# New step lists with 28 whole chunks, an early table load and fewer constant products in a two-layer cross-attention kernel

### Which function is being tuned?

```python
def layer0(x, enc, mask0, mask1):
    q, k, v = split(layernorm(x) @ w_qkv + b_qkv)
    x = x + attention(q, k, v, mask0) @ w_ao + b_ao
    q = layernorm(x) @ w_q + b_q
    k, v = split(enc @ w_kv + b_kv)
    x = x + attention(q, k, v, mask1) @ w_co + b_co
    return x + gelu(layernorm(x) @ w1 + b1) @ w2 + b2      # 512 -> 2048 -> 512

def layer1(x, enc, keys):
    q, k, v = layernorm(x) @ q_w + q_b, enc @ k_w + k_b, enc @ v_w + v_b
    x = x + attention(q, k, v, keys) @ cproj_w + cproj_b
    return x + gelu(layernorm(x) @ fc_w + fc_b) @ proj_w + proj_b
```

### What was edited?

All four step lists are new orders of nearly the same steps, some moved between ScalarE, VectorE and GpSimd. 28 chunks are whole instead of 33. Of the constant products, nine stay ahead of the list, and three instead of six are in it. x1 comes on SyncE's queue ahead of x0, and ScalarE's step xl.1 is gone. The context comes after the first ten weight chunks. ScalarE makes one Exp after it has issued the load of the column vectors. The lag by which the banks of F sums are held in the bank choice is 10 steps instead of 4.

```diff
 PE_ORDER = """
-Z.0.1.1 Z.0.1.0 D.4 D.5 Z.0.0.1 Z.0.0.0 D.0 D.1 D.2 D.3 q.0.1.3 q.0.1.2 q.0.0.2 q.0.0.3 q.0.0.0 K.0.2 K.0.1 K.0.0
-K.0.3 q.0.0.1 q.0.1.0 S.0.0 q.0.1.1 V.0.0.0 V.0.1.3 V.0.0.2 V.0.1.1 V.0.1.0 V.0.1.2 S.0.1 V.0.0.1 T.0.0.3 T.0.0.0
...
+Z.0.1.1 Z.0.1.0 D.100 Z.0.0.0 Z.0.0.1 D.102 D.103 q.0.0.1 q.0.0.3 q.0.0.2 q.0.0.0 K.0.1 K.0.0 K.0.3 K.0.2 V.0.0.1
+q.0.1.1 S.0.0 V.0.0.2 q.0.1.0 V.0.1.1 q.0.1.2 q.0.1.3 V.0.0.0 V.0.1.0 V.0.0.3 T.0.0.3 S.0.1 V.0.1.2 T.0.0.0 A.0.0.3
...
 ACT_ORDER = """
-xl.1 cl cw EZ.0.1.1 EZ.0.0.1 EZ.0.0.0 SH.0.1 rK.0.2 rK.0.1 rK.0.0 Eq.0.0.1 rK.0.3 Eq.0.1.1 rV.0.0 rV.0.3 X.0.0.0
...
+cl cw EZ.0.0.0 EZ.0.1.1 rK.0.1 Eq.0.0.1 rK.0.0 rK.0.3 rK.0.2 rV.0.1 EK.0.0 EK.0.1 rV.0.2 rV.0.0 rV.0.3 EH.3 X.0.0.3
...
 DVE_ORDER = """
-ST.0.1 ST.0.0 ZN.0.1 ZN.0.0 cw EZ.0.1.0 SH.0.0 EH.1 SL.0.0 SL.0.1 sK.0.2 sK.0.1 sK.0.0 sK.0.3 ms EK.0.0 EH.0 EK.0.1
...
+ST.0.1 ST.0.0 ZN.0.1 ZN.0.0 cw EZ.0.1.0 EZ.0.0.1 SH.0.1 SH.0.0 SL.0.1 SL.0.0 sK.0.1 sK.0.0 sK.0.3 sV.0.1 ms Eq.0.0.0
...
 WHOLE = """
-F.0.3 H.0.4 H.0.6 H.1.11 H.1.13 H.1.4 H.1.7 H.1.9 K.1.0 K.1.1 K.1.2 O.0.0 O.0.1 O.1.0 O.1.1 O.1.3 O.2.1 O.2.2 O.2.3
-Q.0.0 Q.0.1 Q.0.2 Q.0.3 Q.1.0 Q.1.1 Q.1.2 Q.1.3 Q.2.0 Q.2.1 Q.2.2 Q.2.3 V.0.1 V.0.2
+H.0.10 H.1.0 H.1.11 H.1.15 H.1.4 H.1.9 K.1.1 K.1.2 K.1.3 O.0.0 O.0.1 O.1.0 O.1.1 O.2.0 O.2.1 O.2.2 Q.0.0 Q.0.1 Q.0.2
+Q.0.3 Q.1.0 Q.1.1 Q.1.2 Q.1.3 Q.2.0 Q.2.1 Q.2.2 Q.2.3
 """
...
-BANK_LAG = {'S': 4, 'T': 0, 'G': 4}
-SP_FIRST = 'x0 w0 enc0 w1 w2 w3 w4 w5 w6 masks w7 w8 enc1 w9'
-SP_LATER = {22: 'row0', 24: 'row1', 29: 'row4', 44: 'row2', 79: 'row3'}
+BANK_LAG = {'S': 4, 'T': 0, 'G': 10}
+SP_FIRST = 'x1 x0 w0 w1 w2 w3 w4 w5 w6 w7 w8 w9 masks enc0 enc1'
+SP_LATER = {24: 'row0', 30: 'row1', 38: 'row2', 54: 'row4', 66: 'row3'}
...
             def load_columns(step):
                 act.dma_start(cols[:], a["cols"]).then_inc(cols_loaded, 16)
+
+                act.wait_ge(half_done, 1)
+                nc.scalar.activation(sums[:, 0, 0:1], minus_half[:], ACT.Exp).then_inc(table_in, 1)
+                act.wait_ge(table_in, 1)
```

More of the change, by code:

```diff
@@ L28 @@
 PE_ORDER = """
-Z.0.1.1 Z.0.1.0 D.4 D.5 Z.0.0.1 Z.0.0.0 D.0 D.1 D.2 D.3 q.0.1.3 q.0.1.2 q.0.0.2 q.0.0.3 q.0.0.0 K.0.2 K.0.1 K.0.0
-K.0.3 q.0.0.1 q.0.1.0 S.0.0 q.0.1.1 V.0.0.0 V.0.1.3 V.0.0.2 V.0.1.1 V.0.1.0 V.0.1.2 S.0.1 V.0.0.1 T.0.0.3 T.0.0.0
-V.0.0.3 K.1.2 T.0.0.2 T.0.0.1 A.0.0.3 A.0.0.0 K.1.1 A.0.0.1 A.0.0.2 T.0.1.2 O.0.0.1 O.0.0.0 T.0.1.1 T.0.1.3 T.0.1.0
-A.0.1.1 A.0.1.2 A.0.1.3 O.0.0.3 A.0.1.0 O.0.0.2 K.1.0 O.0.1.1 O.0.1.3 O.0.1.0 O.0.1.2 Z.1.0.0 Z.1.0.1 K.1.3 q.1.0.1
-q.1.0.0 q.1.0.3 q.1.0.2 Z.1.1.0 Z.1.1.1 S.1.0 V.1.0.0 q.1.1.2 q.1.1.1 q.1.1.0 q.1.1.3 V.1.0.2 V.1.0.1 V.1.0.3 S.1.1
@@ new lines @@
+K.1.3 K.1.1 T.0.0.1 T.0.0.2 V.0.1.3 A.0.0.1 A.0.0.0 A.0.0.2 K.1.2 O.0.0.1 O.0.0.0 T.0.1.0 T.0.1.1 T.0.1.3 O.0.0.2
+O.0.0.3 T.0.1.2 A.0.1.0 A.0.1.1 A.0.1.3 A.0.1.2 O.0.1.1 O.0.1.0 K.1.0 Z.1.0.1 Z.1.0.0 O.0.1.3 O.0.1.2 q.1.0.3
+q.1.0.2 q.1.0.0 q.1.0.1 V.1.1.0 Z.1.1.1 Z.1.1.0 S.1.0 V.1.0.1 q.1.1.0 q.1.1.1 q.1.1.2 q.1.1.3 V.1.0.2 T.1.0.0 S.1.1
+V.1.0.0 V.1.0.3 V.1.1.1 T.1.0.1 V.1.1.3 K.2.1 T.1.0.2 A.1.0.0 A.1.0.1 T.1.0.3 V.1.1.2 O.1.0.1 O.1.0.0 T.1.1.1
+A.1.0.3 A.1.0.2 T.1.1.0 T.1.1.3 T.1.1.2 A.1.1.1 A.1.1.0 A.1.1.3 A.1.1.2 O.1.0.3 O.1.0.2 O.1.1.0 O.1.1.1 O.1.1.2
@@ new lines @@
+O.1.1.3 K.2.0 Z.2.0.1 Z.2.0.0 K.2.3 Z.2.1.0 Z.2.1.1 K.2.2 H.0.10 H.0.9 H.0.4 H.0.14 H.0.2 H.0.13 H.0.6 H.0.0
+F.0.0.10 H.0.5 F.0.1.14 F.0.1.9 H.0.7 F.0.1.10 H.0.3 F.0.0.9 F.0.0.14 F.0.0.6 H.0.8 F.0.1.13 H.0.15 H.0.1 F.0.0.5
+F.0.1.6 H.0.11 F.0.1.7 F.0.0.13 F.0.1.2 F.0.1.5 F.0.0.4 F.0.0.2 F.0.0.7 F.0.1.4 F.0.1.0 H.0.12 F.0.0.11 F.0.0.0
+F.0.0.8 F.0.0.3 F.0.0.15 F.0.0.12 F.0.0.1 F.0.1.11 V.2.0.1 F.0.1.3 F.0.1.1 F.0.1.8 Z.3.0.0 Z.3.0.1 F.0.1.15 F.0.1.12
+q.2.0.1 q.2.0.0 q.2.0.3 q.2.0.2 Z.3.1.1 Z.3.1.0 S.2.0 V.2.0.3 q.2.1.3 q.2.1.2 q.2.1.0 q.2.1.1 V.2.0.0 S.2.1 T.2.0.0
@@ new lines @@
+V.2.0.2 V.2.1.2 T.2.0.3 V.2.1.1 V.2.1.0 T.2.0.2 V.2.1.3 T.2.0.1 A.2.0.0 A.2.0.3 A.2.0.2 A.2.0.1 O.2.0.2 O.2.0.0
+O.2.0.1 T.2.1.0 T.2.1.1 O.2.0.3 T.2.1.3 T.2.1.2 A.2.1.0 A.2.1.1 A.2.1.3 A.2.1.2 O.2.1.0 O.2.1.1 Z.4.0.1 Z.4.0.0
+O.2.1.3 O.2.1.2 h.1.0.4 h.1.0.9 h.1.0.0 h.1.0.11 Z.4.1.1 Z.4.1.0 h.1.0.15 h.1.1.4 h.1.1.9 h.1.1.0 H.1.2 H.1.12
+H.1.14 F.1.1.0 h.1.1.15 H.1.6 H.1.8 H.1.5 F.1.0.0 F.1.1.9 H.1.1 H.1.13 F.1.0.2 F.1.0.4 F.1.0.14 F.1.1.2 F.1.1.4
+F.1.1.14 F.1.0.9 H.1.10 F.1.0.12 F.1.1.12 H.1.7 F.1.1.6 F.1.0.6 H.1.3 F.1.1.15 h.1.1.11 F.1.0.15 F.1.1.13 F.1.1.3
@@ L48 @@
+F.1.0.13 F.1.0.7 F.1.1.1 F.1.1.8 F.1.0.10 F.1.0.3 F.1.0.1 F.1.1.10 F.1.1.7 F.1.1.11 F.1.1.5 F.1.0.8 F.1.0.11 F.1.0.5
 """
 ACT_ORDER = """
-xl.1 cl cw EZ.0.1.1 EZ.0.0.1 EZ.0.0.0 SH.0.1 rK.0.2 rK.0.1 rK.0.0 Eq.0.0.1 rK.0.3 Eq.0.1.1 rV.0.0 rV.0.3 X.0.0.0
-X.0.0.3 X.0.0.1 CV.0.1 X.0.0.2 CT.0.0.3 EH.2 rO.0.3 CV.0.0 X.0.1.2 CT.0.0.2 X.0.1.3 CT.0.0.1 X.0.1.1 X.0.1.0 rO.0.2
-CT.0.1.2 CT.0.1.1 CT.0.1.3 CT.0.1.0 rV.1.1 rK.1.3 CA.0.1.0 rK.2.1 rV.1.3 rV.1.0 EZ.1.0.1 rO.1.2 rV.1.2 Eq.1.0.0
-EK.1.1 rV.2.1 EZ.1.1.0 X.1.0.1 X.1.0.0 rK.2.3 Eq.1.1.1 X.1.0.2 CV.1.0 rH.0.2 X.1.0.3 CT.1.0.0 CT.1.0.2 CT.1.0.1
@@ new lines @@
+X.0.0.0 Eq.0.1.1 X.0.0.1 CT.0.0.3 CV.0.0 X.0.0.2 CT.0.0.0 rO.0.3 X.0.1.1 X.0.1.3 CT.0.0.1 X.0.1.0 rO.0.2 EH.2 EH.1
+CH.0.0.1 X.0.1.2 CV.0.1 rK.1.0 rV.1.1 rV.1.2 CT.0.1.3 CT.0.1.1 CT.0.1.2 CA.0.1.0 rV.1.3 rV.1.0 rK.2.1 EZ.1.0.0
+rO.1.3 EK.1.0 rK.2.0 rO.1.2 Eq.1.0.1 ZN.1.1 rK.2.2 EZ.1.1.0 EZ.1.1.1 X.1.0.0 X.1.0.1 Eq.1.1.1 X.1.0.3 CT.1.0.0
+X.1.0.2 X.1.1.2 CV.1.0 CT.1.0.1 X.1.1.1 X.1.1.0 X.1.1.3 CT.1.0.2 rH.0.9 rK.2.3 rH.0.4 CV.1.1 CH.1.0.1 CT.1.1.3
+CT.1.1.2 CA.1.1.1 rH.0.14 rH.0.2 rH.0.6 ZN.2.0 EZ.2.0.1 rH.0.13 rH.0.7 EK.2.0 EZ.2.1.1 rF.0.10 SH.2.1 rH.0.8 rH.0.3
@@ new lines @@
+GE.0.10 rF.0.9 rH.0.0 rH.0.5 rF.0.6 rF.0.14 EK.2.1 GE.0.14 rF.0.13 GE.0.9 HH.0.10 rH.0.11 GE.0.6 rF.0.2 GE.0.4
+rH.0.15 GE.0.5 GE.0.13 HH.0.6 GE.0.2 rF.0.7 rF.0.4 rF.0.8 rF.0.11 rH.0.1 rF.0.5 rH.0.12 GE.0.0 GE.0.7 rF.0.0 GE.0.3
+GE.0.8 rF.0.15 GE.0.11 rV.2.1 rF.0.12 GE.0.15 HH.0.15 HH.0.11 rV.2.3 rF.0.3 GE.0.1 rF.0.1 rV.2.2 GE.0.12 HH.0.1
+EZ.3.0.1 rO.2.3 rV.2.0 Eq.2.0.0 EZ.3.1.1 X.2.0.0 X.2.0.3 X.2.0.2 X.2.0.1 CV.2.0 CT.2.0.0 X.2.1.0 X.2.1.1 X.2.1.3
+rH.1.12 CH.2.0.1 X.2.1.2 CV.2.1 rF.1.0 CT.2.1.0 rH.1.8 rH.1.14 rH.1.2 CT.2.1.3 CT.2.1.2 CA.2.1.0 CH.2.1.1 EZ.4.0.0
@@ L64 @@
+rH.1.5 rF.1.9 EZ.4.1.1 rH.1.6 SH.4.1 GE.1.4 GE.1.9 HH.1.4 GE.1.0 rH.1.10 rF.1.4 GE.1.12 rH.1.1 rF.1.6 rF.1.14 GE.1.2
+GE.1.14 rH.1.3 rH.1.13 HH.1.9 rF.1.13 rF.1.15 rF.1.3 GE.1.6 GE.1.15 rF.1.2 rH.1.7 rF.1.11 GE.1.13 rF.1.12 rF.1.7
+rF.1.8 GE.1.1 GE.1.8 GE.1.5 HH.1.1 rF.1.10 HH.1.8 rF.1.1 rF.1.5 GE.1.3 GE.1.7 HH.1.7 GE.1.10 GE.1.11 HH.1.10
 """
 DVE_ORDER = """
-ST.0.1 ST.0.0 ZN.0.1 ZN.0.0 cw EZ.0.1.0 SH.0.0 EH.1 SL.0.0 SL.0.1 sK.0.2 sK.0.1 sK.0.0 sK.0.3 ms EK.0.0 EH.0 EK.0.1
-sV.0.0 Eq.0.0.0 sV.0.3 B.0.0.0 M.0.0.0 B.0.0.3 Eq.0.1.0 M.0.0.3 I.0.0.0 B.0.0.2 B.0.0.1 M.0.0.1 I.0.0.3 N.0.0.3
@@ L68 @@
[L68 to L82, removed]
@@ L83 @@
-HL.1.13 HL.1.8 HL.1.0 sF.1.5 HL.1.14 HL.1.2 sH.1.15 HL.1.1 HL.1.3 HH.1.12 sF.1.12 sF.1.2 sF.1.10 HL.1.12 HH.1.6
-sF.1.15 HL.1.6 HH.1.10 HH.1.15 HL.1.5 HL.1.10 HL.1.15 RG.1.0 RG.1.1
+ST.0.1 ST.0.0 ZN.0.1 ZN.0.0 cw EZ.0.1.0 EZ.0.0.1 SH.0.1 SH.0.0 SL.0.1 SL.0.0 sK.0.1 sK.0.0 sK.0.3 sV.0.1 ms Eq.0.0.0
+sV.0.2 B.0.0.3 B.0.0.0 B.0.0.2 M.0.0.3 EH.0 M.0.0.0 sV.0.3 I.0.0.3 B.0.0.1 Eq.0.1.0 I.0.0.0 M.0.0.1 M.0.0.2 N.0.0.0
+B.0.1.3 I.0.0.1 B.0.1.1 B.0.1.2 M.0.1.1 I.0.0.2 B.0.1.0 N.0.0.2 M.0.1.3 I.0.1.1 M.0.1.0 EL.0 N.0.1.1 I.0.1.3
@@ new lines @@
+CT.0.0.2 M.0.1.2 CA.0.0.0 CA.0.0.1 I.0.1.0 sO.0.3 N.0.1.3 EK.1.1 I.0.1.2 N.0.1.2 sK.1.0 EL.3 CT.0.1.0 RO.0.0 ST.1.0
+sV.1.1 EL.1 CA.0.1.1 CH.0.1.1 sV.1.2 ZN.1.0 CL.0.1.1 sV.1.0 EZ.1.0.1 sV.1.3 RO.0.1 ST.1.1 SX.1.1 Eq.1.0.0 sK.2.0
+B.1.0.0 B.1.0.1 M.1.0.0 M.1.0.1 B.1.0.2 I.1.0.0 Eq.1.1.0 B.1.0.3 M.1.0.3 I.1.0.1 M.1.0.2 N.1.0.1 B.1.1.2 B.1.1.0
+M.1.1.2 I.1.0.2 B.1.1.1 I.1.0.3 B.1.1.3 M.1.1.1 N.1.0.3 M.1.1.0 CA.1.0.0 I.1.1.2 I.1.1.1 M.1.1.3 I.1.1.0 N.1.1.1
+CT.1.0.3 I.1.1.3 N.1.1.2 CT.1.1.1 CA.1.0.1 CT.1.1.0 sH.0.9 CL.1.0.1 sK.2.3 sK.2.2 CA.1.1.0 sH.0.4 CH.1.1.1 RO.1.0
```

20 lines of the change are left out of this document (16 added, 4 removed).

### What does the profiler show before the change?

One profiled execution on the slowest core, in us unless ns is written; L12 is line 12 of the kernel. 1 busy time (PEld: TensorE's weight loads), 2 busy tenths in 40 slices (PEclk: granted clock), 3 DMA queues, 4 the chain that ended last, 5 costly groups with the idle time before them and its releaser, 6 DMA issues.

```text
span 224.2 us, 4787 instructions; the slowest of 8 cores (219.7 to 224.2 us)
## 1 busy us (share of the span) xinstructions
PE 212.7 (95%) x1592; PEld 177.2 (79%) x1592; DVE 158.2 (71%) x479; ACT 131.2 (58%) x389; POOL 62.5 (28%) x61
## 2 busy tenths in 40 slices
...
DMA packets 18599, 32.83 MB, mean 146 GB/s; under 512 B 2320, under 2 KB 3088, under 8 KB 18576
## 3 DMA queue, kind: packets, MB, share of 16 engines
...
q10 hardware_dynamic: 288, 0.32, 0.7%
...
HBM read 32.00 MB, written 0.52 MB: 145 GB/s over the span
## 4 chain that ended last, share of the span: by engine, by line
PE 56%; ACT 14%; DVE 12%; DMA 9%; issue 5%; POOL 2%; SPq 0%; DVEq 0%; ACTq 0%
PE banks L481 13%; DMA w_raw<-in_weights 7%; ACT probs L657 7%; PE banks L498 6%; PE banks L500 6%; PE banks L499 6%; PE banks L485 5%; PE banks L489 4%; PE banks L487 4%; PE banks L495 4%; PE banks L573 3%; ACT w_hi L625 2%; DMA x<-in_x 2%; DVE w_lo L813 2%; PE banks L508 2%
## 5 line engine op out<-in xcount | busy, mean ns | idle before, releaser
L813 DVE TENSOR_TENSOR w_lo<-w_raw,w_hi 128x512 fp32r<-128x512 f32 x62 | 45.3, 752 | 19.4 <-ACT w_hi L625 19.3
L625 ACT ACTIVATE w_hi<-w_raw 128x512 fp32r<-128x512 f32 x79 | 46.8, 627 | 20.2 <-DMA w_raw<-in_weights 17.9
L657 ACT ACTIVATE probs<-probs,mn 128x128 f32<-128x128 f32 x96 | 37.2, 393 | 13.1 <-DVE mn L865 13.0
L481 PE MATMUL banks<-src,w_raw 128*128 128x128 f32 (+1 forms) x296 | 36.1, 279 | 0.0
L481 PEld LDWEIGHTS banks<-src,w_raw 128*128 128x128 f32 x296 | 34.8, 192 | 1.6 <-issue 0.8
L989 POOL TENSOR_TENSOR w_lo<-w_raw,w_hi 128x512 fp32r<-128x512 f32 x17 | 22.8, 1350 | 39.2 <-ACT w_hi L625 39.2
L498 PE MATMUL banks<-w_hi,h_hi 128*128 128x512 f32 x62 | 25.5, 411 | 2.7 <-POOL w_lo L989 2.3
L997 POOL TENSOR_TENSOR probs<-probs,rsum 128x512 f32<-128x512 f32 x10 | 11.2, 1121 | 57.9 <-DVE rsum L874 57.9
L499 PE MATMUL banks<-w_lo,h_hi 128*128 128x512 f32 x62 | 24.3, 391 | 0.0
L500 PE MATMUL banks<-w_hi,h_lo 128*128 128x512 f32 x62 | 24.2, 390 | 0.0
L721 ACT ACTIVATE h_raw<-banks,cols 128x256 f32<-128x256 f32 x32 | 14.0, 468 | 9.9 <-PE banks L489 8.1
...
## 6 DMA issues: line engine op xcount, KB each, us to landing
w_raw<-in_weights SPq DMA_DIRECT2D x112, 256.0 KB, 5.0
...
```

What stands on the lines that cost most here:

```text
L481: last = nc.tensor.matmul(dst, w[:, block(c)], whole[:, c, at], start=(c == 0), stop=(c == KC - 1))
L625: nc.scalar.activation(w_hi[:, W_SLOT[chunk], :], w_raw[:, RAW_SLOT[chunk], :], ACT.Copy)\
L657: e = nc.scalar.activation(part, part, ACT.Exp, bias=mn[:, t, j:j + 1], scale=-1.0, accum_out=sums[:, t, j:j + 1])
L813: nc.vector.tensor_tensor(w_lo[:, W_SLOT[chunk], :], w_raw[:, RAW_SLOT[chunk], :], w_hi[:, W_SLOT[chunk], :].bitcast(F32), ALU.subtract).t ...
```

### How fast was the old version?

| | |
|---|---|
| time, median of 3 runs | 226.1 us (225.02 to 226.32) |
| profiled execution: time / span of its slowest core | 226.01 us / 224.2 us |
| spans of the 8 cores | 219.7 to 224.2 us |
| granted TensorE clock | 1.000 on all cores |
| TensorE busy | 212.7 us (95%), 1592 matmuls |
| VectorE / ScalarE / GpSimd busy | 158.2 / 131.2 / 62.5 us |
| HBM read | 32.00 MB, 145 GB/s with the writes |
| chain of waits, by engine | PE 56%, ACT 14%, DVE 12%, DMA 9%, issue 5% |

### What was predicted before the run?

The prediction took TensorE to bound the kernel (busy 212.7 of 224.2 us), with VectorE and ScalarE leading only around the first two attentions. Its sum was 226.1 - 1.3 - 1.6 - 0.5 = 222.7 us, range 219.2 to 226.3.

### Did it help?

Run time went down by 1.0%.

| | before | after |
|---|---|---|
| time, median of 18 runs each | 226.21 us | 224.18 us (221.95 to 227.47) |
| ratio, 95% interval | | 0.9897 (0.9873 to 0.9921) |
| profiled execution: time / span | 226.01 / 224.2 us | 224.01 / 222.2 us |
| spans of the 8 cores | 219.7 to 224.2 us | 219.7 to 222.2 us |
| TensorE / VectorE / ScalarE busy | 212.7 / 158.2 / 131.2 us | 210.7 / 164.9 / 136.2 us |

The kernel became 1.0% faster, about 2.3 us. On another chip, later, the same two kernels stood at 0.9938 (0.9909 to 0.9968), 1.6 us. Some executions are slow, with a lower clock on cores of a die: the ratios, and the spans and core counts of the experiments, leave them out, while the medians of this table hold all 18 runs and differ by 2.0 us.

What follows compares the result with a forecast made beforehand.

Steps and rivals of the forecast that it cites:

- the start: Before the first projection: earlier table load (1.28 us) and three fewer constant products (0.43 us each), overlapping; 1.3 us less.
- the arithmetic: On TensorE: one H chunk and four row chunks, used twice each, split instead of whole; 1.6 us less.
- earlier scores: First attention: first scores 1.1 us earlier again, after fewer query and V products; half counted, 0.5 us less.
- x on one queue changes little: At the start: both x loads on one queue matter little, since constant products keep TensorE busy until the first norm.
- strongest way to the other side: Inside the attentions: new waits from five more chunk splits, plus a late weight load, could give 228.5 us; slower 0.13.

### Why the time fell in the predicted range though two of the terms were off

**The main cause.** The kernel is bound by TensorE's work (busy 212.7 of 224.2 us), and the change takes 2.9 us off it: 1.3 us of constant products (three of 0.43) and 1.6 us of matmuls, from five chunks split instead of whole. TensorE also begins its first transposes 0.8 us earlier. Against that it waits 2.4 us more in between, which leaves 1.3 us; in the median core of the profiled runs the last product ends 1.2 us earlier. The gain is the earlier start's. With the start of the change alone (early table, three products fewer, x1 first on one queue) the old kernel fell to 0.9935 of its time; the whole change measured 0.9897, and 0.9938 on another chip. What the new lists add to the early start is at most a few tenths of a per cent, and not clear of the noise. With the new lists and chunks under the old start it rose to 1.0104: there the new lists save 1.6 us of TensorE's work and give back 2.4 in waits, 2.2 of them in the first attention. In the whole change the first attention has half of the added waits, 1.2 of 2.4 us.

The prediction of 222.7 us was a gain of 3.4 us: 1.3 for the start, 1.6 for the arithmetic, 0.5 for earlier scores. Measured were 2.0 to 2.3 us, and 1.6 on the other chip. That the time lay in the range is in part luck, as two misses have opposite signs: the start brought 0.8 us that was not counted, and the term for the scores should have been a loss of about 1.2 us.

**The start: the counted part right, another left out.** The prediction gave it 1.3 us, as the table load and the constant products would overlap. From the first transposes to the first projection the median core took 3.49 us before, 2.34 after, and 2.17 in the old lists with the new start: 1.15 and 1.3 us less. The two savings do overlap. With three products back in the changed kernel the stretch took 3.47 us, without the early table load 3.50, and with both undone 3.95, not the 4.6 that a sum would give. Where each loss stands alone it shows nearly in full, since the copy of the norm and TensorE are ready at nearly the same moment (10.53 and, by the count of its products, 10.4 us in the trace of the changed kernel). Undone alone, each of the two cost 1.3 us of the mean span of the cores that held full clock (a granted clock of at least 0.997 through the run), with about 0.5 us either way by the spread of the runs.

**x on one queue changes little: the step that failed at the start.** The prediction said that TensorE is busy with constant products until the first norm is ready. On the slowest core before, the norm was the later one: x was there at 5.65 us and the transposes started at 8.35, after 0.55 us in which TensorE stood still for the norm, whose write had begun at 7.67. After, x was there at 4.20, and now the nine products, until 8.2, are what the transposes wait for. In the median core VectorE took up the first x at 5.7 us before and 5.6 with the new lists under the old start, the two kernels with x on two queues, and at 4.1 to 4.9 in the seven with one. The median core started the transposes 0.8 us earlier and the first projection 1.9 us earlier (9.96 after 11.88). No run moved the loads of x alone. Undoing the whole start cost the cores at full clock 2.6 us: the first projection came 2.3 us later, 1.6 from products and table together and 0.7 from x.

**The arithmetic: right as TensorE's work.** A split row product was estimated at 0.70 us, and the trace of the changed kernel has its three pieces 0.23 us apart (TensorE, timeline; the time from start to start counts, as the ends are modelled):

```profile
113.11 0.40 PE L498 MATMUL banks<-w_hi,h_hi 128*128 128x512 f32 x1
113.34 0.39 PE L499 MATMUL banks<-w_lo,h_hi 128*128 128x512 f32 x1
113.57 0.39 PE L500 MATMUL banks<-w_hi,h_lo 128*128 128x512 f32 x1
113.80 0.39 PE L498 MATMUL banks<-w_hi,h_hi 128*128 128x512 f32 x1
```

Making the five chunks whole again cost more than those 1.6 us, 2.6 in the cores at full clock, with a weight load of 5.94 us in the chain of the first MLP that holds TensorE up by about 2 us. A split chunk frees its raw slot as soon as it is split, a whole one with its last product; the prediction did not count that. So the 1.6 us are read from durations and the step list, and the run that undid them has slot waits in it as well.

**The term with the wrong sign: the earlier scores.** The prediction took the first scores to come 1.1 us earlier again, on top of the start, and counted half of it as gain, 0.5 us. They did come early: 3.3 us in all on the median core (21.11 after 24.39). At the transposes of the next norm 1.6 us were left, where the start's 0.8 us and 1.9 us less work up to there would have left 2.7: the waiting after the first scores had grown by 1.2 us. VectorE's new list puts the copy of one tile of turned probabilities behind two remainders; GpSimd works on a remainder and two row biases in the same time, and those VectorE steps then take 1.23 and 1.48 us instead of 0.68 and 0.42. TensorE waits 1.65 us. With that copy alone moved ahead of the two, this wait is gone and the cores at full clock are 1.1 us faster than the changed kernel's (0.7 to 1.5 by the spread of the runs). How much of the wait is the order and how much the slowed steps was not separated. The prediction's strongest way to the other side, new waits in the attentions, was there, at a fraction of the size that it gave (it set 228.5 us for all of them and a late load). The Trainium skill, "SBUF — State Buffer", section "Who interferes with whom", says that a VectorE instruction with two SBUF inputs contends with a GpSimd instruction that reads SBUF, and one with at most one such input, outside the two-port modes, does not. The trace agrees: the remainders, with two, took 1.8 and 3.5 times as long beside GpSimd; the copy out of the banks, with none, took 0.68 us in both places. A two-input step isn't always slowed: with the copy moved, the weight remainder that began just ahead of the row biases kept its 0.68 us.

**A term that was missing: the clock.** The time is that of the slowest of eight cores, and after a pause of TensorE some cores run a few us at half clock. The windows view of the changed kernel, core 5 (TensorE's busy time is the second number; the granted clock, DMA share and GB/s are the last three):

```profile
44.00:46.00 2.00, 1.38 (x9) 0.93 (x7) 2.00 (x2) 0.38 (x1) 2.00 (x3) 1.00 0.80 258
46.00:48.00 2.00, 0.86 (x24) 0.62 (x24) 1.97 (x4) 0.43 (x1) 1.41 (x1) 1.00 0.79 159
48.00:50.00 2.00, 1.68 (x10) 0.92 (x11) 1.90 (x7) 2.00 (x6) 0.93 (x1) 0.64 0.77 226
50.00:52.00 2.00, 2.00 (x4) 0.78 (x3) 2.00 (x5) 0.24 (x1) 0.00 (x0) 0.50 0.09 24
```

and the chain of waits there:

```profile
48.78 3.55 PE banks L495 x4
```

Core 2 did these four records in 1.95 us. The same core 5 with the copy moved:

```profile
44.00:46.00 2.00, 2.00 (x14) 1.52 (x18) 2.00 (x4) 0.95 (x2) 2.00 (x2) 1.00 0.51 108
46.00:48.00 2.00, 1.52 (x33) 0.97 (x33) 1.97 (x3) 1.56 (x5) 2.00 (x2) 1.00 0.62 210
48.00:50.00 2.00, 1.93 (x7) 0.73 (x6) 1.90 (x7) 1.11 (x3) 0.96 (x2) 1.00 0.72 164
50.00:52.00 2.00, 1.89 (x17) 1.72 (x16) 2.00 (x5) 0.00 (x0) 0.00 (x0) 1.00 1.01 331
```

On the later chip, cores with a lowered clock were 10 of 96 in the changed kernel, 2 of 48 with the copy moved, 1 of 136 in the kernel before, and 26 of 48 with the new lists under the old start, where they set the slowest core in 5 of 6 runs. In the changed kernel such a core took 222.1 us against 220.3 for the others. Such cores set the slowest core in 5 of its 12 runs. No loss shows in the medians, though: on that chip the whole time fell by 1.6 us and the span of the cores at full clock by 1.3. 10 of 96 against 2 of 48 is too few to say how much the moved copy takes back.

**What stays open.** In the old lists only 1.1 of the start's 2.0 us reached the end, where the new lists pay the full 2.6 for a late start; the rest went in the first MLP, and no run tells whether the late weight loads there are the kernel's or that chip's. Which chunk matters, by its splits or by the slot it frees, wasn't separated either. The nine constant products ahead of the list were left as they are in every run, though after the change they are what the first transposes wait for on the slowest core. The context's later load, the new order of the loads and the longer bank lag were not tried by themselves.
